# Cross-attention and mixture of experts on one core: shifted scores by four row groups, key fills by DMA, shifts on GpSimd

## The diff under test

- The shifted scores of a half (four heads) become four matmuls of 32 rows, each in a row group of its own and into a bank of its own (2 to 5), in place of four of 128 rows into two alternating banks. They need one release together.
- The exponential reads two banks at once (1024 columns): four a batch in place of eight.
- The values of both halves go into bank 7, the second half accumulated on the first with its columns moved by 16, so one copy, one set of four transposes, one reciprocal and one division a batch are left of two each. The transposed values go into the same bank.
- Queries are transposed into bank 6, which the shifted queries use too.
- The two shift steps (round to float32r, subtract) move from VectorE to GpSimd, and the residual sum too.
- `k_pad` is no longer a product on GpSimd: it is cleared once, and its diagonal blocks are filled by eight DMAs a batch (four a half, 32 x 128 elements each), issued on SyncE from the keys' terms. The fills of batches 2 to 7 stand in SyncE's order ahead of the loads for experts 0 and 1.
- The orders of TensorE, ScalarE and GpSimd around it are changed accordingly, and GpSimd's loop is unrolled.

The diff, cut to its core:

```diff
+            def fill_keys(b):
+                chunk = [first <= b < end for first, end in KEY_PARTS].index(True)
+                for half in range(KVH):
+                    sp.wait_ge(k_terms_ready, chunk + 1)
+                    if b < 2:
+                        sp.wait_ge(k_pad_cleared, b + 1)
+                    else:
+                        sp.wait_ge(st_done, KVH * (b - 2) + half + 1)
+                    for k in range(KV4):
+                        rows = slice(k * ROWS, (k + 1) * ROWS)
+                        sp.dma_start(k_pad[b % 2][rows, half, k, :].bitcast(F32),
+                                     k_hi[rows, b, half * P:(half + 1) * P].bitcast(F32)) \
+                          .then_inc(k_pad_filled[b % 2][half], 16)
             sp.dma_start(wr[:, :, :], wr_in).then_inc(wr_loaded, 16)
+            fill_keys(0)
             sp.dma_start(br[:, :], br_in.partition_broadcast(P)).then_inc(br_loaded, 16)
             sp.dma_start(fold[:, :], fold_in).then_inc(fold_loaded, 16)
...
+            for b in range(2, B):
+                fill_keys(b)
+            for j in range(SHARED):
                 weights1(0, j)
                 weights2(0, j)
...
-            def shifted_scores(b, p, n):
-                half, k = divmod(n, KV4)
-                if k == 0:
-                    pe.wait_ge(t2_copied, KVH * b + half + 1)
-                wait_reuse(pe, probs_ready, KV * b + n - 1)
-                pe.matmul(ps[:, 2 + n % 2, :], k_pad[p][:, half, k, :],
-                          qT[p][:, half, :, :].rearrange("p g q -> p (g q)"), start=True, stop=True).then_inc(st_done, 1)
+            def shifted_scores(b, p, half):
+                pe.wait_ge(t2_copied, KVH * b + half + 1)
+                wait_reuse(pe, probs_ready, PAIRS * b + PAIRS // KVH * half)
+                for k in range(KV4):
+                    rows = slice(k * ROWS, (k + 1) * ROWS)
+                    last = pe.matmul(ps[:, 2 + k, :], k_pad[p][rows, half, k, :],
+                                     qT[p][rows, half, :, :].rearrange("p g q -> p (g q)"), start=True, stop=True)
+                last.then_inc(st_done, 1)
...
                     pe.wait_ge(v_ready, b + 1)
-                pe.wait_ge(probs_ready, KV * b + KV4 * (half + 1))
-                wait_reuse(pe, attT_ready, KVH * b + half)
+                    wait_reuse(pe, att_ready, b)
+                pe.wait_ge(probs_ready, PAIRS * b + PAIRS // KVH * (half + 1))
+                cols = v_cur[p][:, :, :].rearrange("p h w -> p (h w)")
                 for k in range(KV4):
                     n = half * KV4 + k
-                    last = pe.matmul(ps[k * VW:(k + 1) * VW, 5, :], v_cur[p][:, n, :], probs[:, n, :], start=True, stop=True)
+                    at = n * VW - half * VW // KVH
+                    last = pe.matmul(ps[k * VW:(k + 1) * VW, 7, :], cols[:, at:at + VW], probs[:, n, :],
+                                     start=half == 0, stop=half == KVH - 1)
                 last.then_inc(pv_done, 1)
-            def turn_values(b, half):
-                pe.wait_ge(attT_ready, KVH * b + half + 1)
-                wait_reuse(pe, att_ready, KVH * b + half)
+            def turn_values(b):
+                pe.wait_ge(attT_ready, b + 1)
                 for g in range(GROUP):
-                    last = pe.transpose(ps[:, 7, g * P:(g + 1) * P], attT[:, half, g * P:(g + 1) * P], ident)
+                    last = pe.transpose(ps[:, 7, g * P:(g + 1) * P], attT[:, g * P:(g + 1) * P], ident)
                 last.then_inc(att_turned, 1)
...
                 b, p = 2 * i + step, step % 2
+                early = isinstance(b, int) and b < DIRECT
                 for n in range(KV):
-                    scores(b, p, n)
-                    if back:
-                        shifted_scores(b - 1, 1 - p, n)
-                    if late and n == 0:
-                        turn_values(b - 2, 0)
+                    scores(b, p, n, i + step // 2 + 1)
+                    if back and n == 0:
+                        shifted_scores(b - 1, 1 - p, 0)
                     if back and n == 1:
                         shifted_queries(b - 1, 1 - p, 1)
                     if late and n == 1:
                         values(b - 2, p, 1)
                     if n == 2:
                         queries(b, p, 1)
-                    if late and n == 3:
-                        turn_values(b - 2, 1)
-                    if back and n == 5:
+                    if back and n == 4:
+                        shifted_scores(b - 1, 1 - p, 1)
+                    if late and n == 4:
+                        turn_values(b - 2)
+                    if more and n == (6 if early else 5):
+                        queries(b + 1, 1 - p, 0)
+                    if n == (7 if early else 6):
+                        shifted_queries(b, p, 0)
+                    if back and n == 7:
                         values(b - 1, 1 - p, 0)
-                    if n == (KV - 2 if back else KV - 1):
-                        if more:
-                            queries(b + 1, 1 - p, 0)
-                        shifted_queries(b, p, 0)
...
-            def weights_of(b, ns):
-                for n in ns:
-                    if n % KV4 == 0:
-                        wait_reuse(eng, pv_done, KVH * b - 1 + n // KV4)
-                    eng.wait_ge(st_done, KV * b + n + 1)
-                    eng.activation(probs[:, n, :], ps[:, 2 + n % 2, :], ACT.Exp, scale=SOFTMAX_SCALE).then_inc(probs_ready, 1)
-            def values_of(b, half):
-                wait_reuse(eng, att_turned, KVH * b - 1 + half)
-                eng.wait_ge(pv_done, KVH * b + half + 1)
-                eng.activation(attT[:, half, :], ps[:, 5, :], ACT.Copy).then_inc(attT_ready, 1)
+            def weights_of(b, pair):
+                half, part = divmod(pair, PAIRS // KVH)
+                if part == 0:
+                    wait_reuse(eng, pv_done, KVH * (b - 1) + half + 1)
+                    eng.wait_ge(st_done, KVH * b + half + 1)
+                eng.activation(probs[:, 2 * pair:2 * pair + 2, :], ps[:, 2 + 2 * part:4 + 2 * part, :], ACT.Exp,
+                               scale=SOFTMAX_SCALE).then_inc(probs_ready, 1)
+            def values_of(b):
+                wait_reuse(eng, att_turned, b)
+                eng.wait_ge(pv_done, KVH * (b + 1))
+                eng.activation(attT[:, :], ps[:, 7, :], ACT.Copy).then_inc(attT_ready, 1)
...
                 b, p = 2 * i + step, step % 2
-                weights_of(b - 1, range(0, 2))
+                weights_of(b - 1, 0)
                 copy_shifted(b - 1, 1 - p, 1)
+                weights_of(b - 1, 1)
+                copy_queries(b, p, 1)
                 if late:
-                    values_of(b - 2, 1)
-                weights_of(b - 1, range(2, 3))
-                copy_queries(b, p, 1)
-                weights_of(b - 1, range(3, 6))
+                    values_of(b - 2)
+                weights_of(b - 1, 2)
                 for n in splits[1:]:
                     q_hi_of(n - 1)
-                values_of(b - 1, 0)
-                weights_of(b - 1, range(6, 7))
                 if more:
                     copy_queries(b + 1, 1 - p, 0)
+                weights_of(b - 1, 3)
                 copy_shifted(b, p, 0)
-                weights_of(b - 1, range(7, KV))
...
+                    if n % KV4 == 0:
+                        wait_reuse(dve, shift_ready, KVH * (b - 1) + n // KV4 + 1)
                     dve.wait_ge(s_done, KV * b + n + 1)
...
-            def shift_hi(b, p, half):
-                heads = slice(half * (HEADS // KVH), (half + 1) * (HEADS // KVH))
-                dve.wait_ge(s_reduced, KV * b + KV4 * (half + 1))
-                dve.tensor_copy(qsplit[p][:, heads, 3, 0].bitcast(F32R), shift_row[:, heads]).then_inc(shift_hi_ready, 1)
...
+            def denominators(b):
+                dve.wait_ge(att_turned, b + 1)
+                wait_reuse(dve, att_ready, b)
                 dve.reciprocal(rden[:, :], att_out[:, :, HD]).then_inc(rden_ready, 1)
...
+            for n in range(2):
+                pool.memset(k_pad[n][:, :, :, :].rearrange("p h k t -> p (h k t)").bitcast(F32), 0.0).then_inc(k_pad_cleared, 1)
...
-            def keys(b, p, groups=len(KEY_PARTS)):
-                for half in range(KVH):
-                    wait_reuse(pool, st_done, KV * (b - 2) + KV4 * (half + 1))
-                    pool.wait_ge(k_parts_ready, groups)
-                    pool.tensor_tensor(k_pad[p][:, half, :, :],
-                                       k_parts[:, b, half * P:(half + 1) * P].unsqueeze(1).to_broadcast([P, KV4, P]),
-                                       own.unsqueeze(2).to_broadcast([P, KV4, P]), ALU.mult) \
-                        .then_inc(k_pad_ready, 1)
+            def shifts(b, p, half):
+                heads = slice(half * (HEADS // KVH), (half + 1) * (HEADS // KVH))
+                shift_row = shift[:, :, :].rearrange("p n k -> p (n k)")
```

(186 more changed lines are left out.)

9 lines of the change are left out of this document (1 added, 8 removed).

## The program it belongs to

```python
# x: (8, 128, 256), ctx: (8, 128, 64); 32 query heads, 8 key heads, head width 8
x = x + attention(layernorm(x), ctx, ctx)    # softmax(q k^T / sqrt(8)) v, four query heads on each key head
x = x + ffn(layernorm(x))
# ffn: sigmoid router, 4 of 8 groups, 6 of 32 experts, weights normalised, times 2.5;
#      experts and 2 shared ones: square(relu(t @ w1.T)) @ w2.T
```

## The kernel as it stood

| | us |
|---|---|
| median of 3 runs | 307.69 (307.27 to 308.34) |
| the profiled execution's own time | 307.36 |
| its span | 305.6 |
| TensorE busy | 281.0 (92%) |
| VectorE busy | 194.4 (64%) |
| ScalarE busy | 194.8 (64%) |
| GpSimd busy | 110.0 (36%) |

### One profiled run, no edit

One profiled execution on the slowest core, in us unless ns is written; L12 is line 12 of the kernel. 1 busy time (PEld: TensorE's weight loads), 2 busy tenths in 40 slices (PEclk: granted clock), 3 DMA queues, 4 the chain that ended last, 5 costly groups with the idle time before them and its releaser, 6 DMA issues.

```text
span 305.6 us, 4615 instructions
## 1 busy us (share of the span) xinstructions
PE 281.0 (92%) x1328; PEld 206.8 (68%) x1328; DVE 194.4 (64%) x362; ACT 194.8 (64%) x307; POOL 110.0 (36%) x154
## 2 busy tenths in 40 slices
PE   0398989999998999899999999999999999999894
PEld 0254646556554676778888888888888888888673
DVE  2989999898994679358455364463553644634554
ACT  2157878778788455587665765666657666666431
POOL 2796554344260418044322332233223322330220
PEclk9999999999999999999999999999999999999999
DMA  6700000000020101365545354353453543663103
GB/s 221 276 0 1 2 1 1 2 0 0 0 70 2 34 0 32 85 223 174 179 143 164 106 177 132 120 175 117 134 175 103 156 153 120 173 239 104 34 0 139
DMA packets 16269, 30.30 MB, mean 99 GB/s; under 512 B 2144, under 2 KB 10976, under 8 KB 16128
## 3 DMA queue, kind: packets, MB, share of 16 engines
q1 hardware_dynamic: 16112, 29.89, 30.3%
q10 hardware_dynamic: 144, 0.26, 0.3%
HBM read 28.96 MB, written 1.18 MB: 99 GB/s over the span
## 4 chain that ended last, share of the span: by engine, by line
PE 77%; DVE 13%; issue 3%; ACT 3%; POOL 2%; DMA 1%; DVEq 0%; POOLq 0%; ACTq 0%
PE ps L464 28%; PE ps L434 26%; PE ps L312 6%; PE ps L342 5%; PE ps L331 4%; DVE shift L819 3%; PE ps L302 2%; PE ps L350 2%; PE ps L322 2%; DMA x_all<-x_in 1%; DVE qsplit L831 1%; DVE xn L777 1%; POOL w_lo L1132 1%; PE ps L395 1%; DVE qsplit L786 1%
## 5 line engine op out<-in xcount | busy, mean ns | idle before, releaser
L1047 DVE TENSOR_TENSOR act_lo<-act,act_hi 128x1024 fp32r<-128x1024 f32 x33 | 41.5, 1258 | 72.1 <-ACT act_hi L639 72.1
L464 PE MATMUL ps<-act_hi,w_hi 128*128 128x512 f32 x136 | 53.6, 394 | 1.3 <-DVE act_lo L1047 1.1
L464 PE MATMUL ps<-act_lo,w_hi 128*128 128x512 f32 x136 | 53.4, 392 | 0.0
L464 PE MATMUL ps<-act_hi,w_lo 128*128 128x512 f32 x136 | 53.0, 390 | 0.0
L1043 DVE TENSOR_TENSOR act<-probs,gate_bc 128x1024 f32<-128x1024 f32 x30 | 45.0, 1499 | 11.7 <-DMA gate_bc<-gate_scratch 8.5
L434 PE MATMUL ps<-xT_hi,w_hi 128*128 128x512 f32 x128 | 51.0, 398 | 0.5 <-POOL w_lo L1132 0.5
L434 PE MATMUL ps<-xT_lo,w_hi 128*128 128x512 f32 x128 | 50.7, 396 | 0.0
L434 PE MATMUL ps<-xT_hi,w_lo 128*128 128x512 f32 x128 | 50.6, 396 | 0.0
L1132 POOL TENSOR_TENSOR w_lo<-w_raw,w_hi 128x256 fp32r<-128x256 f32 x32 | 29.2, 912 | 58.9 <-ACT w_hi L609 58.9
L1137 POOL TENSOR_TENSOR w_lo<-w_raw,w_hi 128x256 fp32r<-128x256 f32 x34 | 27.0, 794 | 63.9 <-ACT w_hi L614 63.9
L819 DVE TENSOR_REDUCE shift<-ps 128x4 f32<-128x512 f32 x64 | 43.4, 682 | 6.1 <-PE ps L312 5.9
(11 more groups left out here) (123 smaller groups left out, 384.4 us busy)
## 6 DMA issues: line engine op xcount, KB each, us to landing
gate_bc<-gate_scratch SPq DMA_DIRECT2D x30, 512.0 KB, 4.0
w_raw<-w_in SPq DMA_DIRECT2D x68, 128.0 KB, 2.0
v_all<-v_in SPq DMA_DIRECT2D x1, 1024.0 KB, 9.9
krep<-gate_scratch SPq DMA_DIRECT2D x2, 512.0 KB, 5.0
out<-x_all SPq DMA_DIRECT2D x4, 256.0 KB, 2.2
x_all<-x_in SPq DMA_DIRECT2D x1, 768.0 KB, 6.2
krep<-krep_in SPq DMA_DIRECT2D x1, 768.0 KB, 7.6
krep<-krep_in ACTq DMA_DIRECT2D x1, 256.0 KB, 4.3
```

The costliest lines, as they stand in the source:

```text
L464: last = pe.matmul(ps[:, 2 * c + h, :], w[p][:, c, :], a[p][:, toks], start=first and k == 0, stop=final and k == 2)
L1047: dve.tensor_tensor(act_lo[j % 2][:, :], act[j % 2][:, :], act_hi[j % 2][:, :].bitcast(F32), ALU.subtract) \
```

## Measured

The edit cost 2.2% of the run time.

The change made the kernel slower: 314.17 us (median of 4, 313.74 to 314.62) against 307.61 us for the kernel before in the same comparison, a ratio of 1.0222 with a 95% interval of 1.0201 to 1.0243. The profiled execution has a span of 312.2 us, where that of before had 305.6.

What follows compares the result with a forecast made beforehand. ScalarE and the ring of shifted scores were to bound steady batches at 8.2 to 8.4 us. Gains of 5.5 us (five steady batches), 0.5 (first three) and 1 (last) made 7 us less: 300.7 us, range 297.0 to 304.8.

Steps and rivals of the forecast that it cites:

- TensorE's work falls by about 1.3 us a batch: Steady batch, TensorE: one of six transpose groups (0.44 us) goes, and two sets of four shifted-score matmuls cost less.
- four 32-row matmuls to cost about 0.5 us: Shifted scores on TensorE: if row groups overlap, a set costs about 0.5 us in place of 0.92.
- 5.5 were forecast: Steady stretch: five batches at a new period of 8.2 to 8.4 us together give 5.5 us.
- the ring of shifted scores, copy and exponential: Steady batch: a set needs the previous set's exponentials, with the shifted queries' copy between; stops ScalarE about 0.6 us twice.
- ScalarE's work at 7.0 us: Steady batch: four exponentials of about 1.05 us replace eight of 0.60, one 0.60 copy less: about 7.0 us.
- the first three batches would gain 0.5 us: Start, bound by VectorE's shift steps: 0.5 us gain despite GpSimd queueing and key fills of about 0.5 us per issue.
- GpSimd's queue could delay the shifts: First batches: shifts queue on GpSimd behind key products of over 1 us; with the fills, 3 us delay if slower.
- the last batch would gain 1 us and the experts' stage stay untouched: End of attention, where exponentials of 0.6 us and copies chain: about 1 us gain; the experts' 200 us unchanged.
- The strongest way to slower: No row-group overlap, ring over 9.5 us a batch, first batches 3 us late: about 310 us; slower given 0.09.

## Review

### Why the prediction was wrong

**The main cause.** The change takes work from TensorE, but it pays for it with waits for ScalarE that TensorE, in order, cannot pass. The changed kernel took 314.17 us in place of 307.61. By the start of the third batch it is 8.0 us behind. At the second batch TensorE stands still for 4.0 us: the shared experts' weight loads stand behind sixteen key fills in SyncE's order, and ScalarE waits for those weights before it copies the second batch's queries. With these loads held back alone in the kernel before, the kernel lost 3.8 us (306.98 to 310.76 us). After the start the steady batches give back only 0.32 us each, because TensorE waits for ScalarE's copy of the queries twice a batch, once of them at a PSUM bank that queries and shifted queries now share, as the four banks of shifted scores left none. Put alone into the kernel before, the shared bank is the largest price measured: 7.2 us (306.89 to 314.09 us), 0.95 us a steady batch; its wait in the changed kernel is shorter, 0.65 us. Both prices were measured apart, in the kernel before, and their sum is not claimed for the changed one. Neither was taken out of the changed kernel with a clear gain: with the loads first it took 313.51 us (311.58 to 315.44), and with sets of two matmuls, which free a bank, 321.96 us. How the 6.6 us divide is therefore not shown. Batches are counted from 0 below.

**That TensorE's work falls by about 1.3 us a batch: not far off, but the step from work to time failed.** The prediction expected four 32-row matmuls to cost about 0.5 us, and the chain shows 0.43 to 0.44. TensorE's pieces in a steady batch fell from 9.4 to 7.68 us. But the batch takes 9.1 us, since two copies of 0.60 us with their latency stand between. The gain is 0.32 us a batch instead of 1.0 to 1.2, about 1.6 us over five batches where 5.5 were forecast. The prediction read 0.43 us as the price of a matmul that ends a wait; in the row that it took, at 49.86 us, the score waits for nothing and stands right behind the values' matmuls. It left out that the instruction behind a set of 32-row matmuls takes longer as well.

**That ScalarE and the ring of shifted scores, copy and exponential would be the new limit, at 8.2 to 8.4 us: wrong wait.** The prediction put ScalarE's work at 7.0 us, though its own terms (7.58 less 0.6 for the exponentials and 0.6 for a copy) give 6.4; ScalarE was busy 6.59 of 9.10 us. The chain runs through the copies of the queries, one for a shared bank and one because only one score is left between the transposes and the score that needs them. The prediction looked at the copy of the shifted queries and did not price the change's two new waits on bank 6. "Trainium Kernel Development and Optimization" of the Trainium skill, under Best Practices, says that consistent bubbles can mean that SBUF or PSUM ran out, and "TensorEngine Tiling (Array Packing)", under Restrictions and Gotchas, that row tiles write to different banks. This trace agrees with both: one set holds four banks, and a bubble of about 0.65 us recurs at the shared one in each batch.

**That the first three batches would gain 0.5 us: this step failed worst; by batch 2 they had lost 8.0.** The prediction had the price of an issue on SyncE, about 0.5 us, but counted it against the fills alone and not against the loads behind them in the same order. Batch 0 starts 0.6 us late, its first score released by a fill. TensorE then stood still for 4.0 us at batch 1 and worked at half pace: its 512-column score took 0.78 us until 36.6 us, against 0.48 from 23.8 us on before. Batch 1 took 13.8 us in place of 9.9; 2.9 of these 3.9 us are longer busy time of TensorE, with its matmuls at half pace, and 1.0 us is more idle time, in which the longest wait (1.04 us) was for VectorE's split of batch 2's queries. With loads first and TensorE at full pace from 25 to 31 us, batch 1 still took 12.95 us: that wait grew to 1.65 us, and behind it the pace fell to half again. The shared bank alone made batch 1 1.6 us longer in the kernel before. What each of these would be worth alone was not separated.

**That GpSimd's queue could delay the shifts: not the cause here.** With the shifts back on VectorE the kernel took 313.90 us, the same as changed within the spread. It is only the next wait in line once the loads are moved: then a shift behind a key product releases batch 1.

**That the last batch would gain 1 us and the experts' stage stay untouched: a small gain, and more lost behind it.** From the last row maximum to the last values' matmuls 7.9 us passed in place of 8.3 (93.73 to 101.59, 88.77 to 97.02). Behind that the router's second half came late: the second normalising took 2.52 us in place of 1.39 beside GpSimd's weight splits, TensorE ran short of work near 109 us (busy 1.02 of 2 us), and its granted clock was 0.50 from 112 to 114 us. The stretch behind the last maximum grew from 216.8 to 218.5 us, a loss that the prediction had at nothing. With the splits and the loads both moved ahead it was still 218.4 us, so its cause stays open.

**The strongest way to slower** was put down as row groups that don't overlap. They overlapped (0.43 us for four). The fills delayed the first batches, as that sentence also said, but through the loads behind them.

### What to carry to other kernels

When work is taken from the engine that sets the pace, price each wait that the diff adds on it, above all a PSUM bank that two producers come to share: an in-order engine pays the full copy between them, here 0.65 us a batch, and 1.16 where the copy stood behind an exponential. Matmuls taken out of the stream can also lay a copy bare that they hid. A queue of small transfers on SyncE (0.6 us an issue here) delays all behind it in program order, so put loads that an in-order engine will wait for ahead of them, and check which copy stands behind that wait. A gain in busy time (20 us on VectorE here) is worth nothing until the chain of waits has been redrawn with the new order.

### What the runs showed of the hardware

- Four float32r matmuls of 32 rows and 512 columns, in four row groups and banks, took 0.43 to 0.44 us on the chain, against 0.92 us for four of 128 rows in the stream (0.23 each): about half. A set of two took 0.42 to 0.45 us, as long as a set of four. A score right behind a set took 0.43 us in place of 0.23, four transposes 0.59 in place of 0.44. "TensorEngine Tiling (Array Packing)" of the Trainium skill, under Overview, gives up to four times the throughput for 32 rows; the trace stays within that limit, at about two times.
- The granted clock is no proof of the pace at the start. From 13 to 36 us of the changed kernel's profile it reads 1.00, but a 512-column score takes 0.78 us and four transposes 1.05 to 1.12; near 112 us, where 0.50 is granted, a 512-column matmul takes 0.78 us and four transposes 1.12. At full clock they take 0.47 to 0.50 and 0.60. So the start ran at the lower of the two levels, 1.2 GHz, and rose later. Of the Trainium skill, "TensorE: Matmul & The Clock Gate", section "Part 1: The HAM clock gate", warns that the recorded clock events are not always reliable, which these rows bear out.
- How long the start stays at that level varied from kernel to kernel: matmuls were at about 0.5 us from 25 us on with the loads first, fell back at 32.2 us, after TensorE had waited 1.65 us (four transposes 1.12 us, a score 0.78, and here the granted clock reads 0.50), and with GpSimd's weight splits early as well they stayed at 0.78 to 34.5 us, in nearly the same order of work. The times of the first of these spread over 3.9 us.
- The two shift steps take 0.21 and 0.23 us on GpSimd in the steady batches. On VectorE in the kernel before the first took 0.72 to 0.99 us in the steady batches, each time beside GpSimd's product for `k_pad`; back on VectorE in the changed kernel, where no such product runs, it took 0.16 to 0.18 us in the steady batches.
